# Last attention of a six-layer block: softmax denominators from sums of four key blocks in place of two

## What was changed

VectorE now keeps a running sum: at k % 4 = 1 it adds the probabilities of blocks k - 1 and k into s3, at k % 4 = 2 and 3 it adds block k to that sum in place. The ones products of a sum run once for four blocks, behind the v product of the second step after it. The very last block is not added by VectorE; its ones products read p3 directly. ScalarE's wait for a free p3 buffer follows the new order of additions. The copy of the left half (numerators) keeps its place at the eighth block; the copy of the right half (denominators) moves two steps on, behind the addition of that step, and the divide one step further, behind that step's addition.

```diff
             def l3_sums(j):
-                if j % (NB // 2) == 0 and j:
-                    pe.wait_ge(S("l3_oe"), 2 * (j // (NB // 2)))
+                if j % (NB // 4) == 0 and j:
+                    pe.wait_ge(S("l3_oe"), 2 * (j // (NB // 4)))
                 for h in range(HEADS):
                     if h % 2 == 0:
-                        pe.wait_ge(S("l3_add"), 2 * j + h // 2 + 1)
+                        pe.wait_ge(S("l3_add"), 6 * j + 5 + h // 2)
                     i = mm(pp[2][D3 * h:D3 * h + D3, HALF:N], one3[:, :], s3[:, j % 2, h // 2, h % 2 * HALF:h % 2 * HALF + HALF],
-                           start=(j % (NB // 2) == 0), stop=(j % (NB // 2) == NB // 2 - 1))
+                           start=(j % (NB // 4) == 0), stop=(j % (NB // 4) == NB // 4 - 1))
                 i.then_inc(S("l3_sum"), 1)
...
-                if k % 2 == 0 and u:
-                    l3_sums(u // 2 - 1)
-            for k in range(2):
-                for h in range(HEADS):
-                    i = mm(pp[2][D3 * h:D3 * h + D3, HALF:N], one3[:, :], p3[(len(Q3) - 4 + 2 * k + h // 2) % P3][:, h % 2 * HALF:h % 2 * HALF + HALF],
-                           start=False, stop=(k == 1))
+                if k % 4 == 1 and u > 1:
+                    l3_sums(u // 4 - 1)
+            for h in range(HEADS):
+                if h % 2 == 0:
+                    pe.wait_ge(S("l3_add"), 6 * (len(Q3) // 8) - 3 + h // 2)
+                mm(pp[2][D3 * h:D3 * h + D3, HALF:N], one3[:, :], s3[:, (len(Q3) // 8 - 1) % 2, h // 2, h % 2 * HALF:h % 2 * HALF + HALF], start=False, stop=False)
+            for h in range(HEADS):
+                i = mm(pp[2][D3 * h:D3 * h + D3, HALF:N], one3[:, :], p3[(len(Q3) - 2 + h // 2) % P3][:, h % 2 * HALF:h % 2 * HALF + HALF],
+                       start=False, stop=True)
             i.then_inc(S("l3_sum"), 1)
...
                 if p >= P3:
                     act.wait_ge(S("l3_pv"), (p - P3) // 2 + 1)
-                    act.wait_ge(S("l3_add"), 2 * ((p - P3) // 4) + p % 2 + 1)
+                    k = (p - P3) // 2 % 4
+                    act.wait_ge(S("l3_add"), 6 * ((p - P3) // 8) + 2 * max(k - 1, 0) + p % 2 + 1)
...
-            def l3_add(j):
+            def l3_add(u):
+                j, k = divmod(u, 4)
                 for hp in range(2):
-                    dve.wait_ge(S("l3_exp"), 4 * j + 3 + hp)
-                    if j >= 2:
-                        dve.wait_ge(S("l3_sum"), j - 1)
-                    nv.tensor_tensor(s3[:, j % 2, hp, :], p3[(4 * j + hp) % P3][:, :], p3[(4 * j + 2 + hp) % P3][:, :], ALU.add).then_inc(S("l3_add"), 1)
+                    dve.wait_ge(S("l3_exp"), 2 * u + hp + 1)
+                    if k == 1:
+                        if j >= 2:
+                            dve.wait_ge(S("l3_sum"), j - 1)
+                    else:
+                        dve.wait_ge(S("l3_add"), 6 * j + 2 * (k - 2) + hp + 1)
+                    one = p3[(2 * u - 2 + hp) % P3][:, :] if k == 1 else s3[:, j % 2, hp, :]
+                    nv.tensor_tensor(s3[:, j % 2, hp, :], one, p3[(2 * u + hp) % P3][:, :], ALU.add).then_inc(S("l3_add"), 1)
...
-            def l3_take(g):
-                dve.wait_ge(S("l3_pv"), NB * (g + 1))
-                if g:
-                    dve.wait_ge(S("l3_o"), g)
-                nv.tensor_copy(oe3[:, 0:HALF], pp[2][:, 0:HALF]).then_inc(S("l3_oe"), 1)
-                dve.wait_ge(S("l3_sum"), NB // 2 * (g + 1))
-                nv.tensor_copy(oe3[:, HALF:N], pp[2][:, HALF:N]).then_inc(S("l3_oe"), 1)
+            def l3_take(g, one):
+                if one:
+                    dve.wait_ge(S("l3_sum"), NB // 4 * (g + 1))
+                    nv.tensor_copy(oe3[:, HALF:N], pp[2][:, HALF:N]).then_inc(S("l3_oe"), 1)
+                else:
+                    dve.wait_ge(S("l3_pv"), NB * (g + 1))
+                    if g:
+                        dve.wait_ge(S("l3_o"), g)
+                    nv.tensor_copy(oe3[:, 0:HALF], pp[2][:, 0:HALF]).then_inc(S("l3_oe"), 1)
...
-                if u % 2 and u != len(Q3) // 2 - 1:
-                    l3_add(u // 2)
+                if u % 4 and u != len(Q3) // 2 - 1:
+                    l3_add(u)
+                if u % NB == NB - 1:
+                    l3_take(u // NB, 0)
                 if u % NB == 1 and u > NB:
+                    l3_take(u // NB - 1, 1)
+                if u % NB == 2 and u > NB:
                     l3_divide(u // NB - 1)
-                if u % NB == NB - 1:
-                    l3_take(u // NB)
+            l3_take(len(Q3) // 2 // NB - 1, 1)
             l3_divide(len(Q3) // 2 // NB - 1)
```

## What the kernel has to compute

```python
def _L3_attn_ref(x, W_qkv, W_out, b_out):
    qkv = jnp.einsum('bnc,ce->bne', x, W_qkv)
    q, k, v = jnp.split(qkv, 3, axis=-1)
    ...
    q = l2norm_axis1(q)
    k = l2norm_axis1(k)
    sim = jnp.einsum('bihd,bjhd->bhij', q, k) * SCALE
    attn = jax.nn.softmax(sim, axis=-1)
    out = jnp.einsum('bhij,bjhd->bhid', attn, v)
    out = out.transpose(0, 2, 1, 3).reshape(B, N, HEADS * DIM_HEAD)
    return jnp.einsum('bne,ec->bnc', out, W_out) + b_out
```

## Baseline

| | before |
|---|---|
| time, median of three runs | 729.92 us |
| the profiled execution: its own time, its span | 730.44 us, 728.6 us |
| the attention loop, from the first exponential to the last one's start | 560.4 to 655.2 us |
| busy between 580 and 600 us: TensorE, VectorE, ScalarE | 19.99, 16.33, 15.40 us of 20 |
| busy between 620 and 640 us: TensorE, VectorE, ScalarE | 20.00, 14.31, 15.17 us of 20 |
| granted TensorE clock, 580 to 660 us | 1.00 |

### Profiler output for the unedited kernel

How to read it: one execution, slowest core, us unless ns; L and a number is a source line. 1 busy time by engine, 2 the same in 40 slices (tenths; PEclk the granted TensorE clock), 3 DMA queues, 4 the chain that set the end, 5 groups by cost and what they waited for, 6 DMA issues and landing times.

```text
span 728.6 us, 9313 instructions
## 1 busy us (share of the span) xinstructions
PE 608.1 (83%) x3720; PEld 403.9 (55%) x3720; DVE 370.2 (51%) x686; ACT 340.3 (47%) x532; POOL 34.3 (5%) x38
## 2 busy tenths in 40 slices
PE   2999984695976899999799999999775998994664
PEld 2655442352464443446799999999663433331441
DVE  5557876763237233225544444331446776763426
ACT  4564451210035898882433333321265776770263
POOL 2920001000100000000000000000000000000000
PEclk9999997697956999997799999999887999997566
DMA  8030001781040000000001112210000000000000
GB/s 298 4 131 1 1 2 32 278 290 41 14 157 0 0 1 1 0 1 1 0 31 59 59 59 60 59 30 1 1 0 1 0 1 1 1 1 4 0 1 29
DMA packets 9983, 30.06 MB, mean 41 GB/s; under 512 B 1744, under 2 KB 2512, under 8 KB 9680
## 3 DMA queue, kind: packets, MB, share of 16 engines
q1 hardware_dynamic: 8928, 28.11, 11.2%
q10 hardware_dynamic: 1008, 1.30, 0.6%
HBM read 28.88 MB, written 0.52 MB: 40 GB/s over the span
## 4 chain that ended last, share of the span: by engine, by line
PE 70%; DVE 17%; ACT 7%; issue 4%; DMA 2%; ACTq 0%; DVEq 0%
PE pp L919 9%; PE pp L912 8%; PE pp L980 5%; PE pp L709 4%; PE pp L1007 4%; PE pp L780 3%; PE pp L883 2%; PE pp L717 2%; PE pp L787 2%; PE pp L884 2%; DVE q L1788 2%; PE pp L631 2%; PE pp L656 2%; PE pp L610 2%; PE pp L770 2%
## 5 line engine op out<-in xcount | busy, mean ns | idle before, releaser
L1730 DVE TENSOR_TENSOR wbl<-pp,wbh 128x512 fp32r<-128x512 f32 x64 | 40.1, 684 | 82.9 <-ACT wbh L1292 82.9
L1292 ACT ACTIVATE wbh<-pp 128x512 fp32r<-128x512 f32 x64 | 33.5, 601 | 93.8 <-PE pp L884 93.8
L1334 ACT ACTIVATE p<-pp 128x1024 f32<-128x1024 f32 x64 | 62.1, 1022 | 29.3 <-PE pp L980 29.3
L980 PE MATMUL pp<-q,k 128*128 128x512 f32 x128 | 42.6, 449 | 6.9 <-DVE k L1788 6.7
L1238 ACT ACTIVATE g<-pp 128x1024 f32<-128x1024 f32 (+3 forms) x48 | 39.3, 818 | 13.8 <-PE pp L780 8.5
L1690 DVE TENSOR_TENSOR g<-g,cst 128x256 f32<-128x256 f32 x32 | 13.4, 425 | 62.9 <-ACT g L1246 62.9
L980 PEld LDWEIGHTS pp<-q,k 128*128 128x128 f32 x128 | 21.3, 196 | 40.0 <-ACT p L1334 23.8
L919 PE MATMUL pp<-wbh,tzh 128*128 128x256 f32 (+1 forms) x192 | 43.2, 279 | 0.0
L919 PE MATMUL pp<-wbl,tzh 128*128 128x256 f32 (+1 forms) x192 | 43.2, 279 | 0.0
L564 PE MATMUL pp<-xst,wl 128*128 128x512 f32 x68 | 35.4, 521 | 9.3 <-DVE one L1757 3.8
L919 PE MATMUL pp<-wbh,tzl 128*128 128x256 f32 (+1 forms) x192 | 42.4, 275 | 0.0
(11 more groups left out here) (328 smaller groups left out, 1340.4 us busy)
## 6 DMA issues: line engine op xcount, KB each, us to landing
spec<-in_spec SPq DMA_DIRECT2D x16, 576.0 KB, 5.0
mraw<-in_mix SPq DMA_DIRECT2D x1, 4480.0 KB, 13.5
tz<-in_phi SPq DMA_DIRECT2D x16, 256.5 KB, 3.6
tz<-in_phi SPq DMA_DIRECT2D x16, 256.0 KB, 3.2
wraw<-in_proj SPq DMA_DIRECT2D x1, 1312.0 KB, 14.7
cst<-in_cst SPq DMA_DIRECT2D x1, 971.5 KB, 12.0
relp<-in_posw SPq DMA_DIRECT2D x1, 960.0 KB, 4.6
mask<-in_mask ACTq DMA_DIRECT2D x1, 736.0 KB, 10.5
```

The lines of the kernel that those rows point to most:

```text
L980: i = mm(ring[p % 2][:, h * HALF:(h + 1) * HALF], k3[:, g, k * P:k * P + P], q3[:, g, a * HALF:(a + 1) * HALF], start=True, stop=True)
L1334: A_(p3[p % P3][:, :], ring[p % 2][:, :], ACT.Exp).then_inc(S("l3_exp"), 1)
L1730: nv.tensor_tensor(wbl[kc % 2][:, n, :, :, :].rearrange("p n a k e -> p (n a k e)"), banks[q % 4], wbh[kc % 2][:, n, :, :, :].bitcast(F32) ...
```

## A guess before measuring

TensorE was taken to bound the loop, with VectorE's added work eating the saving. Terms +1.5 + 2.1 + 0.4 - 0.6 gave +3.4 us, taken as +2.8: 732.7 us, range 727.5 to 737.0.

## Measured

The edit cost 1.2% of the run time.

The changed kernel takes 739.26 us, the median of four runs (737.78 to 740.78), against 730.11 us for the kernel before in the same comparison (four runs, 729.79 to 730.51). The ratio is 1.0124, with a 95% interval of 1.0107 to 1.0141: 9.1 us slower. The profiled execution has a span of 737.5 us (728.6 before).

What follows compares the result with a forecast made beforehand.

Steps and rivals of the forecast that it cites:

- TensorE bounds the loop and loses 8 x 0.86 = 6.9 us of products: Attention loop: TensorE is the bound; ones groups fall from 17 to 9 at 0.86 us each, 6.9 us less TensorE work.
- a forecast of 19.4: Second half of the attention: eight blocks cost TensorE 4 x 5.28 - 2 x 0.86 = 19.4 us.
- VectorE's additions eat the saving: Second half: 16 more additions, some 19 us, bring a turn on VectorE to about 21.5 us against 21.1; saving gone.
- +1.5 us in steps 0 to 7: First half: one more pair of additions before the copy freeing block 8's accumulator, +2.4 us less some 0.9 of earlier arrival.
- forecast 0.9: First half, before the copy that frees the accumulator for block 8: some 0.9 us of earlier arrival, set against +2.4.
- +2.1 us in steps 8 to 15: Blocks 8 to 15: two more pairs of additions in VectorE's queue, 4.7 us, less about 2.6 us of swallowed waits.
- +0.4 us for the second half: Second half of the attention: a turn on VectorE of about 21.5 us against 21.1, so +0.4 us.
- -0.6 for a shorter tail: At the end of the loop: a shorter tail saves 0.6 us.
- +2.8 us forecast: Whole kernel: the change taken as the forecast, below the summed +3.4, as some waits may overlap better.
- +3.4: Whole kernel: sum of the terms +1.5, +2.1, +0.4 and -0.6 us.

## Looking back

### Why the prediction had the right direction and the wrong size

The main cause of the 9.1 us: 16 further additions on VectorE, 1.22 us each, stand in its in-order queue before results that TensorE needs. TensorE stands idle for them (3.1, 6.7 and 2.3 us in three waits), and its granted clock falls from 1.00 to 0.50 in two of these waits and about 1.1 us behind the third. With the same additions, and TensorE's waits filled with products of a zero matrix, the clock stayed at 1.00 and the loop came back by 5.1 of the 9.0 us. With the running sum's 30 additions in place cut to 64 of 1024 columns, which leaves VectorE less to do than before the change, the loop shrank from 106.75 to 92.4 us and the kernel to 0.9945 of the time before.

- **TensorE bounds the loop and loses 8 x 0.86 = 6.9 us of products: right in the main.** It showed only where VectorE was made light: the loop was then 5.4 us shorter than before, and eight steps took 19.40 us, against a forecast of 19.4. Steps 8 to 15 gave nothing back even there (28.3 us against 28.4).
- **VectorE's additions eat the saving: right.** There were 53.8 us of additions in place of 35.1, and 12 us of waits of TensorE for VectorE in the middle of the loop, in three places.
- **+1.5 us in steps 0 to 7: right, in its parts too.** VectorE came to the low part of step 6 0.75 us earlier (forecast 0.9), and four additions, not two, stood before the copy that frees the accumulator.
- **+2.1 us in steps 8 to 15: this step failed; it measured +6.9.** It was 4.7 us of additions less 2.6 us of VectorE's waits that they would swallow. The additions came as forecast, but the waits grew, from 5.7 to 8.1 us of idle time on VectorE between the copies of steps 7 and 15. One reason is the clock: behind the first wait the v products of a step took 1.94 us instead of 1.06 and the scores 2.08 instead of 1.20, which delayed the ones products that VectorE's next copy waits for (1.90 us of idle time) and the preparation behind it (2.90 us). So the slow clock came back through VectorE's queue. With the clock held at 1.00 VectorE's idle time there was 4.6 us, and these steps cost +3.4 us against before (from copy to copy 31.8 against 28.4 us), nearer the forecast.
- **The order in the queue: the second part of the same miss.** The divide, 4.0 us, now stood between the low parts of steps 10 and 12, and the low part of step 13 cannot begin until TensorE and ScalarE have passed on its input. VectorE worked when TensorE needed the low part, and then stood idle 3.31 us. With the divide moved behind step 12's low part, and the same work on every engine, VectorE's idle time there was 4.8 us and the loop 3.25 us shorter. This gain and the 5.1 us of the filled waits overlap, as the moved divide also shortens a wait behind which the clock was at half; no run joined the two.
- **+0.4 us for the second half, -0.6 for a shorter tail: one small, one right in size.** Steps 16 to 23 measured +1.35. With the clock held they were at -0.2 (20.9 against 21.1 us from copy to copy), so the clock made this difference too. The -0.75 came in steps 24 to 31; from the last copy of the numerators to the end nothing changed (6.5 us both times).
- **The sum: +2.8 us forecast, +9.1 measured, outside the stated range, which ended at 737.0.** The terms added up to +3.4, and 0.6 was taken off because waits might overlap better; they overlapped worse. The kernel with the clock held at 1.00 had a loop 3.9 us longer than before. That it is so near to +3.4 is partly luck, as +3.4 in place of +2.1 and -0.2 in place of +0.4 offset each other. The forecast knew that TensorE would wait and never asked at which clock it would start again.

The Trainium skill, "TensorE: Matmul & The Clock Gate", section "HAM oscillation — how this bites in real kernels", tells of a kernel whose matmuls restart at the lower clock after each wait for a DMA. This trace agrees for its longer waits, with VectorE in the place of the DMA: granted clock 0.50 behind the waits of 3.1, 6.7 and 2.3 us, and 1.00 where they were filled.

The new places of the denominators' copy and the divide are not the cause. In the kernel before, with sums of two blocks, they left the loop at 97.8 us, against 97.7 (ratio of the times 1.0009, 0.9983 to 1.0036). With sums of four blocks and the ones products, the denominators' copy and the divide on the old places the kernel took 745.97 us (ratio 1.0208), with a loop of 108.4 us against 106.75. So going back to the old places gave nothing back. That the new places are better rests on 1.6 us between two single executions.

What stays open: why the stretches outside the loop differ between profiled executions. The loop starts at 566.4 to 568.9 us; from the last divide to the first residual addition it takes 6.5 to 9.9 us; and the rest takes 53.9 us in two kernels, the changed one and the one with the divide moved, at a mean granted clock of 0.72, and 57.5 to 57.8 us in the other five at 0.62. No run aimed at that. In the pair before and after these differences add up to -0.1 us, so the 9.0 us of the loop and the 9.1 us of the time agree partly because they cancel.

### What to carry to other kernels

Before moving work from a bound engine to one at 70 to 80% busy, read what stands behind each place in that engine's queue: here about 19 us of additions were to buy 6.9 us of products, and the loss came where a copy or a low part that the bound engine needs had them in front. Price every new wait of TensorE twice, by its length and by the products behind it at half clock, and check whether a slower product delays the engine that caused the wait. If such work must stay, put what nobody waits for (here the divide) into the queue's idle gaps; that alone gave back 3.25 of 9.0 us.

### What was not expected of the hardware

The granted clock went to 0.50 around waits of 3.1 and 2.3 us, while it stayed at 1.00 at a wait of 0.89 us at 649 us. Behind the wait of 2.3 us the v products still had their usual length of 1.06 us, and the fall came about 1.1 us after TensorE had work again (the mean from 626 to 628 us was 0.90). In the wait of 6.7 us the clock fell while TensorE did nothing, and the first product after it took 0.79 us against 0.50 us for the same product where the wait was filled. Forty-four products of a zero matrix with real data, about 0.24 us each (6.20 us for 26), held the clock at 1.00 and made the kernel faster, although they added about 10.7 us of products to the engine that bounds it.
